# High and low second weights side by side in the result product of a mixture-of-experts kernel

## The chip, the cores and the metric

The kernel runs on one core of a Trainium2 chip. Its time is the device time in microseconds of one execution, and a kernel's time is the median of its runs. Lower is better.

## What is computed

The input `x` has 16 sequences of 512 tokens with 256 features. The block is modulated by a condition `c` and has two halves, both in float32:

```python
x = x + ga * attn(layernorm(x) * (1 + ca) + sa)
h = layernorm(x) * (1 + cb) + sb
scores = softmax(h @ router_w)                 # 8 experts
weights, experts = top_k(scores, 2)
for k in range(2):                             # choice k of every token
    # each expert takes at most 1024 tokens, in order of their number
    y_e = gelu(xe @ w1[e]) @ w2[e]             # 256 -> 1024 -> 256
    out += y * weights[:, k]
x = x + gb * (out + bias)
```

The change touches only the product with `w2[e]` and what is done with its result.

## The kernel before

Every float32 product is made of three passes of TensorE in a reduced float32 format (F32R): each operand is split into a high part, which is the value rounded to F32R, and a low part, which is the rest. The product is high x high + high x low + low x high, all added up in PSUM.

**Front part** (`attend_and_route`, up to about 390 us). It does attention, the second layer norm and the routing, and it scatters each token's row, with its number and shares, into a block list in DRAM (`expert_in`). It also writes `x` with the gated bias to the output. The change does not touch it.

**Expert part** (`experts`). It goes over M = 32 blocks `m` of BLK = 512 rows: 8 experts, K = 2 choices, NB = 2 blocks each, so four blocks (`PER`) share an expert's weights. Each engine has its order of work written out by hand, as a function of its own, and they meet at semaphores that count up.

TensorE (`tensor`) does for each block four quarters q. In each it calls `hidden(m, q)` (L1277 to L1279): two tiles of 128 hidden features, each the sum over C = 2 chunks of three matmuls of 512 columns, so 12 matmuls into `ps_h`. In the first quarter `turn_x(m + 1)` (L1263) follows, with 8 transposes. Then comes `result(m - 1, q)` for the block before: 128 rows of it, summed over FC = 8 chunks of hidden features, three matmuls of 256 columns each (L1291 to L1293), so 24 into `ps_y`. In all three the part of `g` is the stationary operand, whose 128 x 128 tile is loaded ahead of each matmul, and the second weights (`w2_hi`, `w2_lo`, two tiles) stream. `ps_y` has two banks of 512 float32 columns, of which the first 256 are used; call j uses bank j % 2 and so waits (`y_ready`) for VectorE to be through with call j - 2. The results of the last block come in four calls in a row at the end.

ScalarE (`scalar`) makes `g` with gelu from `ps_h` (L1234) and its high part `g_hi` (L1238), the high parts of the turned input (`x_hi`) and of the weights (`w1_top` L1224, `w2_top` L1229).

VectorE (`vector`) makes the low parts: `g_rest` (L1333) for `g_lo`, `x_lo` (L1315), `w1_rest` (L1320), `w2_rest` (L1325). Its `result(m, j)` (L1344) scales a result from PSUM by the token's share and by the gathered gate `gb`, into `y`. After the last quarter of a block, `add_so_far` (L1351) adds to each of four tiles of `y` what the output already has for these tokens. In the last block it follows each result at once. The order within a quarter is `g_rest`, `x_lo` (second quarter), `result`, a weight split (third quarter of two blocks in four), and the four adds behind the fourth quarter.

GpSimd (`gpsimd`) issues the indirect DMAs, four a block of each kind: gates (`gather_gates`, L1173, which waits for `y_ready`), the output so far (`gather_so_far`, L1181) and the scatter of `y` to the output (L1188, which waits for `sum_ready`). In even blocks (m % NB == 0) the gather of the output so far waits until the scatter before it has landed. SP (`sync`) loads blocks and weights.

Of the kernel before, what the change touches and what calls it, by code (L numbers as in the profile page):

```python
# [6 lines left out]
F32 = mybir.dt.float32  # L7
# [1077 lines left out]
def experts(nc, sb, ps, sem, w1, w2, w1_raw, w2_raw, in_blocks, ident, gates_dram, out_flat, ends):  # L1085
    DEEP = 4
    w1_hi = sb("w1_hi", [P, 2, C, F], F32R)
    w1_lo = sb("w1_lo", [P, 2, C, F], F32R)
    w2_hi = sb("w2_hi", [P, 2, FC, D], F32R)
    w2_lo = sb("w2_lo", [P, 2, FC, D], F32R)  # L1090
    xin = sb("xin", [P, 2, J, RW])
    ids = sb("ids", [P, DEEP, J, 2], U32)
    share = sb("share", [P, DEEP, J, K])
# [5 lines left out]
    gb = sb("gb", [P, 2, J, D])  # L1099
    so_far = sb("so_far", [P, 2, J, D])  # L1100
    y = sb("y", [P, 2, J, D])
    ps_x = ps("ps_x", [P, C, BLK])
    ps_h = ps("ps_h", [P, 2, 2, BLK])
    ps_y = ps("ps_y", [P, 2, 512])
# [6 lines left out]
    gb_in = [sem("gb_in0"), sem("gb_in1")]  # L1111
    so_far_in = [sem("so_far_in0"), sem("so_far_in1")]
    y_out = [sem("y_out0"), sem("y_out1")]
    cleared, meta_ready, sum_ready = map(sem, "cleared meta_ready sum_ready".split())
    xT_done, xhi_ready, xlo_ready, h_done, g_ready, ghi_ready, glo_ready, y_done, y_ready = map(
        sem, "xT_done xhi_ready xlo_ready h_done g_ready ghi_ready glo_ready y_done y_ready".split())

# [97 lines left out]
    def scalar(act):  # L1215
        def x_hi(m):
            act.wait_ge(xT_done, m + 1)
            after(act, h_done, PAIRS * (m - 1))
            act.activation(xT_hi[:, m % 2], ps_x[:, :, :], ACT.Copy).then_inc(xhi_ready, 1)

        def w1_top(e):
            after(act, w1_in, 16 * e)
            after(act, h_done, PAIRS * PER * (e - 1))
            act.activation(w1_hi[:, e % 2], w1_raw[:, :, :], ACT.Copy).then_inc(w1hi_ready, 1)  # L1224

        def w2_top(e):
            after(act, w2_in, 16 * e)
            after(act, y_done, J * PER * (e - 1))
            act.activation(w2_hi[:, e % 2], w2_raw[:, :, :], ACT.Copy).then_inc(w2hi_ready, 1)  # L1229

        def gelu(m, q):
            act.wait_ge(h_done, PAIRS * m + q + 1)
            after(act, glo_ready, PAIRS * m + q - 1)
            act.activation(g[:, q % 2], ps_h[:, q % 2], ACT.Gelu_apprx_tanh).then_inc(g_ready, 1)  # L1234
            act.wait_ge(g_ready, PAIRS * m + q + 1)
            if q == 0:
                after(act, y_done, J * (m - 1))
            act.activation(g_hi[:, m % 2, 2 * q:2 * q + 2], g[:, q % 2], ACT.Copy).then_inc(ghi_ready, 1)  # L1238

        act.wait_ge(ends.first_w_in, 32)  # L1240
        front_over(act)
        w1_top(0)
        w2_top(0)
        x_hi(0)
        for m in range(M):
            nxt = m // PER + 1
            for q in range(PAIRS):
                gelu(m, q)
                if q == 1 and m + 1 < M:
                    x_hi(m + 1)  # L1250
                if q == 2 and m % PER == 1 and nxt < E:
                    w1_top(nxt)
                if q == 2 and m % PER == 2 and nxt < E:
                    w2_top(nxt)

    def tensor(pe):
        def turn_x(m):
            pe.wait_ge(xin_in[m % 2], 16 * visits(m))
            after(pe, xhi_ready, m)
            after(pe, xlo_ready, m)  # L1260
            for j in range(J):
                for c in range(C):
                    last = pe.transpose(ps_x[:, c, j * P:(j + 1) * P], xin[:, m % 2, j, c * P:(c + 1) * P],  # L1263
                                        ident[:, :])
            last.then_inc(xT_done, 1)

        def hidden(m, q):
            w, par = m // PER % 2, m % 2
            if q == 0:
                pe.wait_ge(xhi_ready, m + 1)  # L1270
                pe.wait_ge(xlo_ready, m + 1)
            after(pe, g_ready, PAIRS * m + q - 1)
            for f in (2 * q, 2 * q + 1):
                to = ps_h[:, q % 2, f % 2]
                fs = slice(f * P, (f + 1) * P)
                for c in range(C):
                    pe.matmul(to, w1_hi[:, w, c, fs], xT_hi[:, par, c], start=(c == 0), stop=False)  # L1277
                    pe.matmul(to, w1_hi[:, w, c, fs], xT_lo[:, par, c], start=False, stop=False)  # L1278
                    last = pe.matmul(to, w1_lo[:, w, c, fs], xT_hi[:, par, c], start=False, stop=(c == C - 1))  # L1279
            last.then_inc(h_done, 1)  # L1280

        def result(m, j):
            w, par = m // PER % 2, m % 2
            if j == 0:
                pe.wait_ge(ghi_ready, PAIRS * m + PAIRS)
                pe.wait_ge(glo_ready, PAIRS * m + PAIRS)
            after(pe, y_ready, J * m + j - 1)
            to = ps_y[:, j % 2, 0:D]
            rows = slice(j * P, (j + 1) * P)
            for f in range(FC):  # L1290
                pe.matmul(to, g_hi[:, par, f, rows], w2_hi[:, w, f], start=(f == 0), stop=False)  # L1291
                pe.matmul(to, g_hi[:, par, f, rows], w2_lo[:, w, f], start=False, stop=False)  # L1292
                last = pe.matmul(to, g_lo[:, par, f, rows], w2_hi[:, w, f], start=False, stop=(f == FC - 1))  # L1293
            last.then_inc(y_done, 1)

        front_over(pe)
        turn_x(0)
        for m in range(M):
            if m % PER == 0:
                pe.wait_ge(w1lo_ready, m // PER + 1)  # L1300
            if m % PER == 1:
                pe.wait_ge(w2lo_ready, m // PER + 1)
            for q in range(PAIRS):
                hidden(m, q)
                if q == 0 and m + 1 < M:
                    turn_x(m + 1)
                if m > 0:
                    result(m - 1, q)
        for j in range(J):
            result(M - 1, j)  # L1310

    def vector(dve):
# [9 lines left out]

        def w2_rest(e):
            dve.wait_ge(w2hi_ready, e + 1)
            dve.tensor_tensor(w2_lo[:, e % 2], w2_raw[:, :, :], w2_hi[:, e % 2].bitcast(F32),  # L1325
                              ALU.subtract).then_inc(w2lo_ready, 1)

        def g_rest(m, q):
# [7 lines left out]
        def result(m, j):  # L1336
            k = m // NB % K
            dve.wait_ge(y_done, J * m + j + 1)
            if j == 0:
                dve.wait_ge(meta_ready, m + 1)  # L1340
                dve.wait_ge(gb_in[m % 2], 16 * J * visits(m))
                if m > 1:
                    dve.wait_ge(y_out[m % 2], 16 * J * visits(m - 2))
            dve.scalar_tensor_tensor(y[:, m % 2, j], ps_y[:, j % 2, 0:D], share[:, m % DEEP, j, k:k + 1],  # L1344
                                     gb[:, m % 2, j], ALU.mult, ALU.mult).then_inc(y_ready, 1)

        def add_so_far(m, j):
            if j == 0:
                dve.wait_ge(so_far_in[m % 2], 16 * J * visits(m))
            dve.wait_ge(y_ready, J * m + j + 1)  # L1350
            dve.tensor_tensor(y[:, m % 2, j], y[:, m % 2, j], so_far[:, m % 2, j],  # L1351
                              ALU.add).then_inc(sum_ready, 1)

# [46 lines left out]
```

## Time and profile before

| | |
|---|---|
| median of 3 runs | 1172.44 us (1168.78 to 1172.86) |
| the profiled execution's own time | 1164.34 us |
| its span, first to last instruction | 1162.6 us |
| instructions | 19266, of them 7158 matmuls |
| granted TensorE clock over the span | 0.972 |

The profile is of one execution. Its page gives busy time by engine, and further views of the same trace give single stretches: windows (busy time of each engine between two times), waits (who waited for whom), and the timeline (instructions in order of time, with the idle time ahead of each in brackets and what ended it). PE is TensorE, DVE VectorE, ACT ScalarE, POOL GpSimd. The end of a matmul is modelled and overlaps the next, so the distance between starts is what one costs in a row of them.

### The profile page before, as it was taken

To read this page: it belongs to the slowest core of one execution; us is meant where nothing else is said; L and a number is where in the kernel's file an instruction comes from. 1 tells how busy PE (TensorE), PEld (TensorE's weight loads), DVE (VectorE), ACT (ScalarE), POOL (GpSimd) and SP (SyncE) were. 2 spreads that over 40 slices of the span, in tenths; PEclk is the share of its full clock that TensorE was granted. 3 is DMA by queue.
4 is the path that set the end of the run, shared out by engine and by line. 5 is a ranking of instruction groups with operands and counts; after the bars stand their busy time and mean duration, and the time that the engine had idled before them with its cause. 6 is when DMAs were issued, how large, how long until landed. Compare 5 with 4: busy or idle time off the path is not lost.

```text
span 1162.6 us, 19266 instructions
## 1 busy us (share of the span) xinstructions
PE 1101.0 (95%) x7158; PEld 982.3 (84%) x7158; DVE 614.9 (53%) x1519; ACT 557.7 (48%) x901; POOL 623.6 (54%) x661
## 2 busy tenths in 40 slices
PE   6899999999995399999999999999999999999995
PEld 4788888888885389999999999999999999999995
DVE  7478888887876244345434444434444533444332
ACT  4567676776743264345334434434444434533430
POOL 1015354553546723746648557566574574755744
PEclk9999999999995599999999999999999999999998
DMA  8996757767674713324323323432432432322311
GB/s 310 356 315 184 191 165 157 199 152 175 203 147 123 218 51 132 105 86 133 120 80 127 133 78 99 163 101 77 153 119 74 154 100 88 105 78 78 104 56 68
DMA packets 55581, 161.53 MB, mean 139 GB/s; under 512 B 11317, under 2 KB 19976, under 8 KB 53440
## 3 DMA queue, kind: packets, MB, share of 16 engines
q0 software_dynamic: 29184, 83.40, 26.1%
q1 hardware_dynamic: 26304, 76.91, 19.1%
q8 instruction: 57, 0.93, 0.3%
q14 instruction: 36, 0.29, 0.1%
HBM read 101.61 MB, written 67.83 MB: 146 GB/s over the span
## 4 chain that ended last, share of the span: by engine, by line
PE 87%; DVE 8%; issue 2%; DMA 1%; ACT 1%; POOL 0%; SPq 0%; DVEq 0%; POOLq 0%
PE ps_y L1291 11%; PE ps_y L1293 10%; PE ps_y L1292 10%; PE ps_h L1277 10%; PE ps_h L1279 10%; PE ps_h L1278 10%; PE ps_s L673 3%; PE ps_s L705 2%; PE ps_x L1263 2%; DVE x L922 2%; PE ps_kv L630 2%; PE ps_qo L686 2%; PE ps_T L697 2%; PE ps_kv L632 1%; PE ps_kv L631 1%
## 5 line engine op out<-in xcount | busy, mean ns | idle before, releaser
L1333 DVE TENSOR_TENSOR g_lo<-g,g_hi 128x1024 fp32r<-128x1024 f32 x128 | 157.0, 1227 | 412.0 <-ACT g_hi L1238 412.0
L1234 ACT ACTIVATE g<-ps_h 128x1024 f32<-128x1024 f32 x128 | 131.2, 1025 | 414.9 <-PE ps_h L1279 414.9
L1291 PE MATMUL ps_y<-w_hi,g_hi 128*128 128x256 f32 x1024 | 291.8, 285 | 0.7 <-issue 0.7
L1293 PE MATMUL ps_y<-w_hi,g_lo 128*128 128x256 f32 x1024 | 288.7, 282 | 0.0
L1292 PE MATMUL ps_y<-w_lo,g_hi 128*128 128x256 f32 x1024 | 288.1, 281 | 0.0
L1188 POOL DMA_INDIRECT out_dram<-y,ids x128 | 136.6, 1067 | 208.8 <-DVE y L1351 175.0
L382 POOL DMA_INDIRECT expert_in<-h,row x128 | 135.4, 1058 | 162.3 <-DVE h L962 87.7
L1277 PE MATMUL ps_h<-xT_hi,w_hi 128*128 128x512 f32 x512 | 203.4, 397 | 2.5 <-DVE xT_lo L1315 2.5
L1279 PE MATMUL ps_h<-xT_hi,w_lo 128*128 128x512 f32 x512 | 202.9, 396 | 0.0
L1278 PE MATMUL ps_h<-xT_lo,w_hi 128*128 128x512 f32 x512 | 202.3, 395 | 0.0
L1291 PEld LDWEIGHTS ps_y<-w_hi,g_hi 128*128 128x128 f32 x1024 | 193.0, 188 | 4.9 <-issue 0.8
L1292 PEld LDWEIGHTS ps_y<-w_lo,g_hi 128*128 128x128 f32 x1024 | 193.3, 189 | 4.3
L1293 PEld LDWEIGHTS ps_y<-w_hi,g_lo 128*128 128x128 f32 x1024 | 192.8, 188 | 0.0
L1181 POOL DMA_INDIRECT so_far<-out_dram,ids x128 | 146.7, 1146 | 63.1 <-issue 36.7
L1173 POOL DMA_INDIRECT gb<-gates_dram,ids x128 | 154.8, 1209 | 38.5 <-issue 33.8
L1238 ACT ACTIVATE g_hi<-g 128x1024 fp32r<-128x1024 f32 x128 | 135.8, 1061 | 4.1
L1279 PEld LDWEIGHTS ps_h<-xT_hi,w_lo 128*128 128x128 f32 x512 | 96.9, 189 | 22.7
L1277 PEld LDWEIGHTS ps_h<-xT_hi,w_hi 128*128 128x128 f32 x512 | 97.0, 189 | 19.9 <-issue 2.8
L1278 PEld LDWEIGHTS ps_h<-xT_lo,w_hi 128*128 128x128 f32 x512 | 97.3, 190 | 17.2
L1344 DVE SCALAR_TENSOR_TENSOR y<-ps_y,share,gb 128x256 f32<-128x256 f32 x128 | 61.4, 479 | 16.1 <-PE ps_y L1293 16.1
L630 PE MATMUL ps_kv<-wqkv_hi,hT_hi 128*128 128x512 f32 x128 | 55.3, 432 | 7.7 <-DVE kv L876 7.4
L1263 PE MATMUL ps_x<-ident,xin 128*128 128x128 f32 x256 | 34.0, 277 | 21.3 <-DMA xin<-expert_in 21.3
(174 smaller groups left out, 1685.6 us busy)
## 6 DMA issues: line engine op xcount, KB each, us to landing
expert_in<-zeros SPq DMA_DIRECT2D x16, 1040.0 KB, 16.9
xin<-expert_in SPq DMA_DIRECT2D x32, 520.0 KB, 3.6
w_raw<-in_L_ffn_w SPq DMA_DIRECT2D x16, 1024.0 KB, 6.4
xt<-in_L_attn_x SPq DMA_DIRECT2D x16, 512.0 KB, 6.8
xt<-gates_dram POOLq DMA_DIRECT2D x16, 512.0 KB, 9.5
out_dram<-x SPq DMA_DIRECT2D x16, 512.0 KB, 5.0
out_dram<-gates_dram POOLq DMA_DIRECT2D x16, 512.0 KB, 7.6
gates<-gates_dram SPq DMA_DIRECT2D x16, 384.0 KB, 6.4
```

The source lines that it names most:

```text
L382: pool.indirect_dma_start(out=expert_in, out_offset=bass.IndirectOffsetOnAxis(ap=at, axis=0), in_=h2[:, par, j], in_offset=None, bounds_ch ...
L1173: pool.indirect_dma_start(out=gb[:, m % 2, j], out_offset=None, in_=gates_dram, in_offset=index(m, j, SEL)).then_inc(gb_in[m % 2], 16)
L1181: pool.indirect_dma_start(out=so_far[:, m % 2, j], out_offset=None, in_=out_flat, in_offset=index(m, j, TOK), bounds_check=B * T - 1, oob_ ...
L1188: pool.indirect_dma_start(out=out_flat, out_offset=index(m, j, TOK), in_=y[:, m % 2, j], in_offset=None, bounds_check=B * T - 1, oob_is_er ...
L1238: act.activation(g_hi[:, m % 2, 2 * q:2 * q + 2], g[:, q % 2], ACT.Copy).then_inc(ghi_ready, 1)
L1277: pe.matmul(to, w1_hi[:, w, c, fs], xT_hi[:, par, c], start=(c == 0), stop=False)
L1278: pe.matmul(to, w1_hi[:, w, c, fs], xT_lo[:, par, c], start=False, stop=False)
L1279: last = pe.matmul(to, w1_lo[:, w, c, fs], xT_hi[:, par, c], start=False, stop=(c == C - 1))
L1291: pe.matmul(to, g_hi[:, par, f, rows], w2_hi[:, w, f], start=(f == 0), stop=False)
L1292: pe.matmul(to, g_hi[:, par, f, rows], w2_lo[:, w, f], start=False, stop=False)
L1293: last = pe.matmul(to, g_lo[:, par, f, rows], w2_hi[:, w, f], start=False, stop=(f == FC - 1))
L1333: dve.tensor_tensor(g_lo[:, m % 2, 2 * q:2 * q + 2], g[:, q % 2], g_hi[:, m % 2, 2 * q:2 * q + 2].bitcast(F32), ALU.subtract).then_inc(glo ...
```

## The change

The two tiles of second weights become one, `w2_parts`, in which for each chunk the high 256 columns and the low 256 columns lie side by side. ScalarE and VectorE write their part of it in `w2_top` and `w2_rest`. `result` on TensorE issues one matmul of 512 columns, `g_hi` with both parts, which fills a whole bank of `ps_y`: high x high in the first half, high x low in the second. One matmul of 256 columns, `g_lo` with the high weights, adds to the second half. VectorE's `result` scales the second half into a new tile `y_rest`, scales the first half into `y` as before, and adds the two; a new semaphore `whole_ready` tells that the sum is there, and `add_so_far` waits for it in place of `y_ready`.

```diff
@@ -1086,8 +1086,7 @@
     DEEP = 4
     w1_hi = sb("w1_hi", [P, 2, C, F], F32R)
     w1_lo = sb("w1_lo", [P, 2, C, F], F32R)
-    w2_hi = sb("w2_hi", [P, 2, FC, D], F32R)
-    w2_lo = sb("w2_lo", [P, 2, FC, D], F32R)
+    w2_parts = sb("w2_parts", [P, 2, FC, 2, D], F32R)
     xin = sb("xin", [P, 2, J, RW])
     ids = sb("ids", [P, DEEP, J, 2], U32)
     share = sb("share", [P, DEEP, J, K])
@@ -1099,6 +1098,7 @@
     gb = sb("gb", [P, 2, J, D])
     so_far = sb("so_far", [P, 2, J, D])
     y = sb("y", [P, 2, J, D])
+    y_rest = sb("y_rest", [P, 2, D])
     ps_x = ps("ps_x", [P, C, BLK])
     ps_h = ps("ps_h", [P, 2, 2, BLK])
     ps_y = ps("ps_y", [P, 2, 512])
@@ -1111,7 +1111,7 @@
     gb_in = [sem("gb_in0"), sem("gb_in1")]
     so_far_in = [sem("so_far_in0"), sem("so_far_in1")]
     y_out = [sem("y_out0"), sem("y_out1")]
-    cleared, meta_ready, sum_ready = map(sem, "cleared meta_ready sum_ready".split())
+    cleared, meta_ready, whole_ready, sum_ready = map(sem, "cleared meta_ready whole_ready sum_ready".split())
     xT_done, xhi_ready, xlo_ready, h_done, g_ready, ghi_ready, glo_ready, y_done, y_ready = map(
         sem, "xT_done xhi_ready xlo_ready h_done g_ready ghi_ready glo_ready y_done y_ready".split())
 
@@ -1226,7 +1226,7 @@
         def w2_top(e):
             after(act, w2_in, 16 * e)
             after(act, y_done, J * PER * (e - 1))
-            act.activation(w2_hi[:, e % 2], w2_raw[:, :, :], ACT.Copy).then_inc(w2hi_ready, 1)
+            act.activation(w2_parts[:, e % 2, :, 0], w2_raw[:, :, :], ACT.Copy).then_inc(w2hi_ready, 1)
 
         def gelu(m, q):
             act.wait_ge(h_done, PAIRS * m + q + 1)
@@ -1285,12 +1285,13 @@
                 pe.wait_ge(ghi_ready, PAIRS * m + PAIRS)
                 pe.wait_ge(glo_ready, PAIRS * m + PAIRS)
             after(pe, y_ready, J * m + j - 1)
-            to = ps_y[:, j % 2, 0:D]
+            to, to_rest = ps_y[:, j % 2], ps_y[:, j % 2, D:2 * D]
             rows = slice(j * P, (j + 1) * P)
             for f in range(FC):
-                pe.matmul(to, g_hi[:, par, f, rows], w2_hi[:, w, f], start=(f == 0), stop=False)
-                pe.matmul(to, g_hi[:, par, f, rows], w2_lo[:, w, f], start=False, stop=False)
-                last = pe.matmul(to, g_lo[:, par, f, rows], w2_hi[:, w, f], start=False, stop=(f == FC - 1))
+                pe.matmul(to, g_hi[:, par, f, rows], w2_parts[:, w, f].rearrange("p a d -> p (a d)"),
+                          start=(f == 0), stop=False)
+                last = pe.matmul(to_rest, g_lo[:, par, f, rows], w2_parts[:, w, f, 0],
+                                 start=False, stop=(f == FC - 1))
             last.then_inc(y_done, 1)
 
         front_over(pe)
@@ -1322,7 +1323,7 @@
 
         def w2_rest(e):
             dve.wait_ge(w2hi_ready, e + 1)
-            dve.tensor_tensor(w2_lo[:, e % 2], w2_raw[:, :, :], w2_hi[:, e % 2].bitcast(F32),
+            dve.tensor_tensor(w2_parts[:, e % 2, :, 1], w2_raw[:, :, :], w2_parts[:, e % 2, :, 0].bitcast(F32),
                               ALU.subtract).then_inc(w2lo_ready, 1)
 
         def g_rest(m, q):
@@ -1341,13 +1342,17 @@
                 dve.wait_ge(gb_in[m % 2], 16 * J * visits(m))
                 if m > 1:
                     dve.wait_ge(y_out[m % 2], 16 * J * visits(m - 2))
+            dve.scalar_tensor_tensor(y_rest[:, j % 2], ps_y[:, j % 2, D:2 * D], share[:, m % DEEP, j, k:k + 1],
+                                     gb[:, m % 2, j], ALU.mult, ALU.mult)
             dve.scalar_tensor_tensor(y[:, m % 2, j], ps_y[:, j % 2, 0:D], share[:, m % DEEP, j, k:k + 1],
                                      gb[:, m % 2, j], ALU.mult, ALU.mult).then_inc(y_ready, 1)
+            dve.wait_ge(y_ready, J * m + j + 1)
+            dve.tensor_tensor(y[:, m % 2, j], y[:, m % 2, j], y_rest[:, j % 2], ALU.add).then_inc(whole_ready, 1)
 
         def add_so_far(m, j):
             if j == 0:
                 dve.wait_ge(so_far_in[m % 2], 16 * J * visits(m))
-            dve.wait_ge(y_ready, J * m + j + 1)
+            dve.wait_ge(whole_ready, J * m + j + 1)
             dve.tensor_tensor(y[:, m % 2, j], y[:, m % 2, j], so_far[:, m % 2, j],
                               ALU.add).then_inc(sum_ready, 1)
```

## Rows read from the trace of the kernel before

**Rows 1.** The page, part 1: busy us, share of the span, instructions.
```profile
PE 1101.0 (95%) x7158; PEld 982.3 (84%) x7158; DVE 614.9 (53%) x1519; ACT 557.7 (48%) x901; POOL 623.6 (54%) x661
```

**Rows 2.** Windows: us, busy us (instructions) by engine, granted clock, DMA share, GB/s.
```profile
430.00:1130.00 700.00, 700.00 (x4536) 635.60 (x4536) 301.57 (x403) 299.95 (x282) 413.53 (x412) 1.00 0.32 105
```

**Rows 3.** Waits, 420 to 1140: who waited for whom, us in total, times, longest.
```profile
DVE g_lo L1333 <- ACT g_hi L1238: 398.6, 123, 4.5
POOL out_dram L1188 <- DVE y L1351: 174.1, 16, 22.4
...
POOL out_dram L1188 <- DVE y L1344: 0.9, 3, 0.3
```

**Rows 4.** Timeline, TensorE, last block: start us, duration us, instruction.
```profile
1138.43 0.36 PE L1291 MATMUL ps_y<-w_hi,g_hi 128*128 128x256 f32 x1 [0.67 <-issue]
1138.62 0.28 PE L1292 MATMUL ps_y<-w_lo,g_hi 128*128 128x256 f32 x1
...
1149.78 0.28 PE L1293 MATMUL ps_y<-w_hi,g_lo 128*128 128x256 f32 x1
```

**Rows 5.** Timeline, TensorE, in blocks of the steady part.
```profile
508.61 1.03 PE L1263 MATMUL ps_x<-ident,xin 128*128 128x128 f32 x8
509.40 0.36 PE L1291 MATMUL ps_y<-w_hi,g_hi 128*128 128x256 f32 x1
...
512.33 0.39 PE L1277 MATMUL ps_h<-xT_hi,w_hi 128*128 128x512 f32 x1
...
512.79 0.41 PE L1279 MATMUL ps_h<-xT_hi,w_lo 128*128 128x512 f32 x1
513.03 0.40 PE L1277 MATMUL ps_h<-xT_hi,w_hi 128*128 128x512 f32 x1
...
515.12 0.28 PE L1291 MATMUL ps_y<-w_hi,g_hi 128*128 128x256 f32 x1
...
518.00 0.40 PE L1277 MATMUL ps_h<-xT_hi,w_hi 128*128 128x512 f32 x1
...
556.26 0.36 PE L1291 MATMUL ps_y<-w_hi,g_hi 128*128 128x256 f32 x1
...
1094.49 1.04 PE L1263 MATMUL ps_x<-ident,xin 128*128 128x128 f32 x8
```

**Rows 6.** Timeline, VectorE, last block and end.
```profile
1137.10 1.23 DVE L1333 TENSOR_TENSOR g_lo<-g,g_hi 128x1024 fp32r<-128x1024 f32 x1 [4.01 <-ACT g_hi L1238]
1138.24 0.48 DVE L1344 SCALAR_TENSOR_TENSOR y<-ps_y,share,gb 128x256 f32<-128x256 f32 x1
1138.64 1.42 DVE L1351 TENSOR_TENSOR y<-y,so_far 128x256 f32<-128x256 f32 x4
...
1150.10 0.48 DVE L1344 SCALAR_TENSOR_TENSOR y<-ps_y,share,gb 128x256 f32<-128x256 f32 x1 [1.90 <-PE ps_y L1293]
1150.62 0.42 DVE L1351 TENSOR_TENSOR y<-y,so_far 128x256 f32<-128x256 f32 x1
```

**Rows 7.** Timeline, VectorE, the quarter with the split of the second weights.
```profile
546.57 1.23 DVE L1333 TENSOR_TENSOR g_lo<-g,g_hi 128x1024 fp32r<-128x1024 f32 x1 [2.87 <-ACT g_hi L1238]
...
548.37 2.29 DVE L1325 TENSOR_TENSOR w_lo<-w_raw,w_hi 128x2048 fp32r<-128x2048 f32 x1 [0.18 <-ACT w_hi L1229]
552.19 1.23 DVE L1333 TENSOR_TENSOR g_lo<-g,g_hi 128x1024 fp32r<-128x1024 f32 x1 [1.53 <-ACT g_hi L1238]
```

**Rows 8.** Timeline, GpSimd, the last scatters.
```profile
1118.38 1.01 POOL L1188 DMA_INDIRECT out_dram<-y,ids  x1 [10.48 <-DVE y L1351]
...
1149.95 0.97 POOL L1188 DMA_INDIRECT out_dram<-y,ids  x1 [0.30 <-issue]
1151.84 0.97 POOL L1188 DMA_INDIRECT out_dram<-y,ids  x1 [0.92 <-DVE y L1351]
```

**Rows 9.** Timeline, VectorE and GpSimd around 525 us.
```profile
524.95 2.29 DVE L1320 TENSOR_TENSOR w_lo<-w_raw,w_hi 128x2048 fp32r<-128x2048 f32 x1 [0.19 <-ACT w_hi L1224]
...
525.50 2.56 POOL L1173 DMA_INDIRECT gb<-gates_dram,ids  x1 [0.30 <-issue]
```

## The prediction

> **What bounds the kernel now.** I first read the page's busy times: TensorE is busy for 95% of the span [rows 1]. A share over the whole span hides stages, so next comes the table by windows: from 430 to 1130 us TensorE is busy for all 700.00 us, at a granted clock of 1.00 (the 2.4 GHz level), while VectorE has 301.57 us of work, ScalarE 299.95 and GpSimd 413.53 [rows 2]. That is the expert part, the only part the change touches. The table of waits says the same from the other side: VectorE alone waits 398.6 us for the high part of `g`, which ScalarE makes once TensorE is through with it [rows 3], and in the windows' 700 us TensorE has no idle time for anybody [rows 2]. So a microsecond of TensorE's stream is a microsecond of the kernel, and work on the other engines is free as long as nothing in TensorE's path, or behind its end, comes to wait for it.
>
> A busy TensorE says nothing of the cost of one matmul, because matmuls overlap: a 256-column one is drawn as 0.28 us, yet the next starts 0.12 us later. What counts is the distance from start to start, the pitch.
>
> **Pitch of the narrow matmul (256 columns).** In the last block 96 of them stand in a row. From the second (start 1138.62) to the last (1149.78) there are 94 steps: 11.16 / 94 = 0.1187 us [rows 4]. Mid-kernel, a run from 515.12 to 518.00 has 24, so 0.1200 [rows 5]. The longer run weighs more: I take 0.1188.
>
> **Pitch of the wide one (512 columns).** A call of `hidden` is 12 of them: 512.33 to 515.12 gives 0.2325 [rows 5]. Check by the whole block: the transposes of two blocks start at 508.61 and, 25 blocks on, at 1094.49, so 23.44 us a block [rows 5]. A block holds 48 wide ones, 11.16; 8 transposes, 0.79 (508.61 to 509.40); 24 narrow ones behind them, 2.93 (509.40 to 512.33, the first of them slow); and 72 more, 8.55. That makes 23.43. It closes.
>
> **Removed and added on TensorE.** For each of 8 chunks `result` now issues three narrow matmuls (high x high, high x low, low x high), 3 x 0.1188 = 0.3564 us. After the change: one wide and one narrow, 0.2325 + 0.1188 = 0.3513 us. Columns streamed are the same, 768; only one instruction and one weight load in three go. The gain is 5.1 ns a chunk, not a third. There are 32 blocks x 4 calls x 8 chunks = 1024 chunks. One call gives nothing: behind the last one ahead of 1138.43 TensorE stands 0.67 us, until `g_lo` of the last block, started at 1137.10 and lasting 1.23, is done [rows 4, 6], and would only stand longer. So 1016 x 5.1 ns = **5.2 us less**.
>
> No row has a wide and a narrow matmul in turn on every step, so both ends: single wide steps go from 0.23 (two in 0.46, 512.33 to 512.79) to 0.24 (512.79 to 513.03) [rows 5]. With 0.23 the gain is 7.6 ns, 7.7 us in all; with 0.24 it is a loss of 2.4 ns, 2.4 us in all. I keep 0.2325, because where wide meets narrow the rows show nothing special: the first two wide ones behind a narrow run take 0.23 each, and the narrow run between two wide ones takes 24 ordinary steps [rows 5].
>
> The Trainium skill (TensorE: Matmul & The Clock Gate, Back-to-back issue gap) puts the warm gap at N / 2.4 GHz + 2.5 ns. By it a merge would give only the 2.5 ns, 2.5 us in all, and the kernel would end at 1170.8; the trace has 0.1188 where that rule has 0.109 and 0.2325 where it has 0.216, so it does not agree in level.
>
> **Added on VectorE.** Each of 128 calls gains a SCALAR_TENSOR_TENSOR out of PSUM (0.48 us, as L1344) and a TENSOR_TENSOR of 256 columns (0.42, as L1351) [rows 6]: 115 us of busy time. What it adds in line: two independent ones start 0.40 apart (1138.24 to 1138.64), and one add behind its source costs 0.42 + 0.04 = 0.46 (1150.10 + 0.48 to 1150.62) [rows 6]. So 0.86 us a call. Cover: the tightest quarter is the one with the split of the second weights. There VectorE does `g_lo` at 546.57, then a result, the split from 548.37 to 550.66, and then idles 1.53 us to the next `g_lo` [rows 7]. With 0.86 more, of which 0.18 goes into a wait for ScalarE ahead of the split, 0.85 us of idle is left. Quarters with the four running adds have more: these take 1.42 in place of the split's 2.29 [rows 6]. If the cover were gone, a late `g_lo` still has slack: the one of 552.19 to 553.42 is first read by `result` at 556.26, 2.8 us later [rows 5, 7]. So nothing on TensorE's path.
>
> `y_ready` now comes one operation (0.40) later. TensorE waits for it two calls back, and calls are 5.7 us apart (509.40 to 515.12) [rows 5], and GpSimd before the gathers of gates, where all waits of GpSimd for L1344 are 0.9 us [rows 3]. Both cost nothing. The bank is read for 0.88 instead of 0.48 us, inside the same 5.7. The copies of the second weights now write every other stretch of 256 columns, 8 times on ScalarE and 8 on VectorE; no row prices that, and even a doubled 2.29 overruns the 0.85 of idle by 1.4 and stays inside the 2.8. Nothing.
>
> **The end of the kernel is not covered.** The last matmul is followed by L1344 at 1150.10, the add at 1150.62, and the last scatter at 1151.84 [rows 6, 8]. There the 0.86 counts whole: **0.9 us more** (bounds 0.8, as 0.40 + 0.42 without a gap, and 0.98, as 0.48 + 0.46 and rounding).
>
> **A second path to the end runs on GpSimd.** It starts a scatter at 1118.38, released by an add of VectorE after a wait of 10.48, and then VectorE does not hold it again until the scatter of 1149.95, over at 1150.92; with the usual 0.30 between two, the last scatter could start at 1151.22, and starts at 1151.84 [rows 8]. Its start moves with TensorE (5.2 less 0.2) and with the later adds (+0.9), its end likewise, so 0.6 us of slack stay. But it shares something with VectorE: GpSimd's gather that starts at 525.50 takes 2.56 us beside a weight split that runs from 524.95 to 527.24 [rows 9]; the scatters of [rows 8], beside short work, take 1.0. The added add of 0.42 us could hold one GpSimd instruction each by at most that much; eight fall in this stretch, 3.4 us at most, 2.8 over the slack. Expected: overlaps are few (4 x 0.42 of 23.4 us), 0.1 to 0.4 us, inside the slack. Elsewhere GpSimd waits 174.1 us for VectorE in 16 turns, so a delay there is absorbed [rows 3].
>
> The Trainium skill (SBUF — State Buffer, Who interferes with whom) says that a VectorE instruction with two SBUF inputs contends with a GpSimd instruction that reads SBUF, and that the second of them blocks fully. The row at 525.50 agrees. By it the change brings 128 more blockers, and it speaks against the change at the very end only.
>
> **Sum.** 5.2 less, 0.9 more: 4.3 us less. The profiled execution took 1164.34 us (span 1162.6), so it would be 1160.0; the median of the three runs shown is 1172.44, 8.1 higher and outside their spread, and all terms above are of the profiled one. Taken off the median: **1168.1 us**. Faster and slower begin 0.5% away, about what a measurement of this kernel can tell from no change; that is 5.9 us, and the forecast lies just inside it.
>
> **Rivals.**
> A. *More relief.* The transposes have 128 columns, half of the narrow matmul's 256, and still take nearly as long: 0.79 us from the first of 8 to the first matmul behind them, so 0.10 to 0.11 each [rows 5]. That looks like the time of a weight load, and the narrow 0.1188 is near it. If it is the loads that hold it, then one load in three less, with a wide matmul to hide behind, could bring a chunk to 0.2325 + 0.11 = 0.3425. That is 13.9 ns, 14.1 us in all, and 1159.2; half of the relief gives 1166.3, three quarters 1162.7. Against: the narrow run between two wide ones takes 2.88 us, no less than one far from them [rows 4, 5]. Chance 0.13.
> B. *Less.* The merge gives half or less, or GpSimd's path ends last and takes 1.5 to 2.8 back: 1169.5 to 1171.5. For it: the 2.56 of [rows 9]. Chance 0.20.
> C. *Slower.* In the new order the load for a wide matmul must fit behind a narrow one and the wide one slips to 0.24 at each chunk, the upper value seen. Then 2.4 us more on TensorE and 0.9 at the end, 1175.7. It decides from a chunk of 0.3556 us on, 4 ns above my sum. Against: the two wide ones right behind a narrow run take 0.23 [rows 5]. Chance 0.09.
> D. *The change does not do what it says* for time, the pitch being set by columns alone: a gain of 0, and 0.9 us more, 1173.3. Chance 0.05.
>
> **Numbers.** The forecast, from 1165.6 (wide steps of 0.23: 7.7 less, 0.9 more) to 1169.5 (where B begins), has 0.53. Over 0.5% faster: most of A (0.11) and the upper part of the forecast with the scatter of a median of three, whose runs lie 4.1 us apart (0.15): 0.26. Over 0.5% slower: part of C and D, 0.07. The rest, 0.67, is no change. The range of 8 in 10 reaches down over three quarters of A and up over B to D: 1162.0 to 1173.0; what is left out is the rest of A (0.04), C (0.09) and some of D and of the scatter.
>
> **What would show it.** TensorE has 1024 matmuls fewer, a row of 128x512 into `ps_y` and one of 128x256; a block takes 23.27 us in place of 23.44; VectorE has 115 us more work and idles over 0.5 us in the split's quarter; the tail from the last matmul to the last scatter is 0.86 longer. Wrong would be: a block above 23.4 or below 23.1, a wait of TensorE in the steady part, or a last scatter released by GpSimd's own queue.

## The result and the profile after

The changed kernel takes 1158.4 us (median of 11 runs, 1156.1 to 1166.94) where the kernel before takes 1168.67 (11 runs, 1164.69 to 1172.86). The ratio is 0.9939, 95% interval 0.9916 to 0.9963: 0.6% faster, 7.1 us. The forecast was 4.3 us less than 1172.44, so 1168.1, with a range from 1162.0 to 1173.0: the direction held, and the time lies below the range. The profiled execution took 1156.91 us with a span of 1155.2, against 1164.34 and 1162.6 before: 7.4 less.

Single executions differ by some 7 us in what comes ahead of the expert part (its first hidden matmul starts anywhere from 397.7 to 404.9 us in the traces of this study), so below I compare blocks and distances inside the expert part, and use whole times only with their interval.

The page of the changed kernel: busy times and the groups around the change (busy us, mean ns, then idle time ahead of them).

```profile
PE 1093.8 (95%) x6134; PEld 930.3 (81%) x6134; DVE 719.1 (62%) x1775; ACT 557.8 (48%) x901; POOL 622.2 (54%) x661
...
L1291 PE MATMUL ps_y<-w_parts,g_hi 128*128 128x512 f32 x1024 | 365.9, 396 | 0.7 <-issue 0.7
...
L1293 PE MATMUL ps_y<-w_parts,g_lo 128*128 128x256 f32 x1024 | 287.3, 281 | 0.0
```

1024 matmuls are gone (7158 before [rows 1]), and the two groups of narrow ones with them; VectorE has 104 us more, from 614.9 to 719.1. TensorE is still the one that is busy nearly all the time. The windows and the waits of the steady part say that it has not begun to wait for VectorE's new work:

```profile
430.00:1130.00 700.00, 699.35 (x3619) 592.84 (x3618) 402.82 (x649) 303.25 (x285) 416.77 (x417) 1.00 0.32 106
```

```profile
DVE g_lo L1334 <- ACT g_hi L1238: 290.2, 123, 3.6
...
PE ps_y L1291 <- issue: 0.7, 1, 0.7
```

VectorE went from 301.57 to 402.82 us in 700, and its own waiting for `g_hi` shrank from 398.6 to 290.2 us [rows 2, 3]: the new work went into waits. The one wait of TensorE is the 0.7 us ahead of the last block's first call, as before [rows 4].

The timeline of TensorE, to be laid beside [rows 5]:

```profile
507.45 1.03 PE L1263 MATMUL ps_x<-ident,xin 128*128 128x128 f32 x8
508.24 0.47 PE L1291 MATMUL ps_y<-w_parts,g_hi 128*128 128x512 f32 x1
...
511.11 0.39 PE L1277 MATMUL ps_h<-xT_hi,w_hi 128*128 128x512 f32 x1
...
513.89 0.40 PE L1291 MATMUL ps_y<-w_parts,g_hi 128*128 128x512 f32 x1
...
516.68 0.39 PE L1277 MATMUL ps_h<-xT_hi,w_hi 128*128 128x512 f32 x1
...
1086.52 1.03 PE L1263 MATMUL ps_x<-ident,xin 128*128 128x128 f32 x8
```

From the transposes at 507.45 to those at 1086.52 it is 25 blocks, 23.163 us each, where it was 23.44. The call behind the transposes takes 2.87 us (508.24 to 511.11) for 2.93, a plain call 2.79 (513.89 to 516.68) for 2.88, and even the hidden call, which nobody touched, 2.78 (511.11 to 513.89) for 2.79. The first hidden matmul of the expert part starts at 398.13 and the last matmul at 1141.46: 743.33 us, against 397.73 to 1149.78, 752.05, before. That is **8.7 us less**.

The end, VectorE and GpSimd, to be laid beside [rows 6, 8], with the last matmul of all:

```profile
1141.46 0.28 PE L1293 MATMUL ps_y<-w_parts,g_lo 128*128 128x256 f32 x1
```

```profile
1141.78 0.48 DVE L1345 SCALAR_TENSOR_TENSOR y_rest<-ps_y,share,gb 128x256 f32<-128x256 f32 x1 [0.53 <-PE ps_y L1293]
1142.18 0.48 DVE L1347 SCALAR_TENSOR_TENSOR y<-ps_y,share,gb 128x256 f32<-128x256 f32 x1
1142.69 0.42 DVE L1350 TENSOR_TENSOR y<-y,y_rest 128x256 f32<-128x256 f32 x1
1143.15 0.43 DVE L1356 TENSOR_TENSOR y<-y,so_far 128x256 f32<-128x256 f32 x1
```

```profile
1112.43 1.71 POOL L1188 DMA_INDIRECT out_dram<-y,ids  x1 [0.30 <-issue]
...
1141.58 0.97 POOL L1188 DMA_INDIRECT out_dram<-y,ids  x1 [0.30 <-DVE y L1356]
1142.86 1.10 POOL L1188 DMA_INDIRECT out_dram<-y,ids  x1 [0.30 <-issue]
1144.37 0.97 POOL L1188 DMA_INDIRECT out_dram<-y,ids  x1 [0.41 <-issue]
```

From the last matmul to the last scatter it is now 2.91 us (1141.46 to 1144.37), before 2.06 (1149.78 to 1151.84): **0.85 us more**. The expert part also starts 0.4 us later; 8.7 less, 0.85 more and 0.4 more make 7.5 less, and the spans differ by 7.4.

### The profile page after: what moved, and what is told of

It is laid out like the page before. It is cut to its first block, busy times and chain, and to the rows that moved or that the text cites. A ratio compares the mean times of both kernels' runs of the same rounds, so it can differ in the third digit from the quotient of the medians.

```text
span 1155.2 us, 17474 instructions
## 1 busy us (share of the span) xinstructions
PE 1093.8 (95%) x6134; PEld 930.3 (81%) x6134; DVE 719.1 (62%) x1775; ACT 557.8 (48%) x901; POOL 622.2 (54%) x661
## 4 chain that ended last, share of the span: by engine, by line
PE 83%; DVE 8%; issue 3%; POOL 2%; DMA 1%; ACT 1%; SPq 0%; DVEq 0%; POOLq 0%
PE ps_y L1291 19%; PE ps_h L1279 10%; PE ps_h L1277 10%; PE ps_h L1278 10%; PE ps_y L1293 10%; PE ps_s L673 3%; PE ps_s L705 3%; PE ps_x L1263 3%; DVE x L922 2%; PE ps_kv L630 2%; PE ps_T L697 2%; PE ps_qo L686 2%; PE ps_kv L631 2%; PE ps_kv L632 1%; PE ps_qo L647 1%
## 5 line engine op out<-in xcount | busy, mean ns | idle before, releaser
L1291 PE MATMUL ps_y<-w_parts,g_hi 128*128 128x512 f32 x1024 | 365.9, 396 | 0.7 <-issue 0.7
L1293 PE MATMUL ps_y<-w_parts,g_lo 128*128 128x256 f32 x1024 | 287.3, 281 | 0.0
L1188 POOL DMA_INDIRECT out_dram<-y,ids x128 | 141.0, 1101 | 202.4 <-DVE y L1356 168.4
L1291 PEld LDWEIGHTS ps_y<-w_parts,g_hi 128*128 128x128 f32 x1024 | 192.3, 188 | 44.1 <-issue 1.0
L1293 PEld LDWEIGHTS ps_y<-w_parts,g_lo 128*128 128x128 f32 x1024 | 192.4, 188 | 3.8
L1173 POOL DMA_INDIRECT gb<-gates_dram,ids x128 | 147.0, 1148 | 38.5 <-issue 33.8
L1345 DVE SCALAR_TENSOR_TENSOR y_rest<-ps_y,share,gb 128x256 f32<-128x256 f32 x128 | 61.2, 479 | 9.9 <-PE ps_y L1293 9.9
L1350 DVE TENSOR_TENSOR y<-y,y_rest 128x256 f32<-128x256 f32 x128 | 54.8, 428 | 4.4
```

Source lines behind the costliest of these rows:

```text
L1173: pool.indirect_dma_start(out=gb[:, m % 2, j], out_offset=None, in_=gates_dram, in_offset=index(m, j, SEL)).then_inc(gb_in[m % 2], 16)
L1188: pool.indirect_dma_start(out=out_flat, out_offset=index(m, j, TOK), in_=y[:, m % 2, j], in_offset=None, bounds_check=B * T - 1, oob_is_er ...
L1291: pe.matmul(to, g_hi[:, par, f, rows], w2_parts[:, w, f].rearrange("p a d -> p (a d)"), start=(f == 0), stop=False)
L1293: last = pe.matmul(to_rest, g_lo[:, par, f, rows], w2_parts[:, w, f, 0], start=False, stop=(f == FC - 1))
```

## The experiments

What was open is why TensorE's stream became 8.7 us shorter and not 5.2. Two theories. *Sequence*: what a matmul costs depends on which widths stand beside it, so a wide one between narrow ones is cheaper than my sum of two pitches. *Place*: the rest comes from where the operands now lie in SBUF. A third, rival A of the prediction, is *load*: narrow matmuls are held by their weight load, and with fewer loads they are not.

Block lengths below are from the transposes of one block to those of another, 23 to 25 blocks on. For the table at the end I took all start-to-start distances between 430 and 1120 us from each trace. A *plain* call of `result` is one behind a hidden call, a *turned* one stands behind the transposes. Experiments 5 to 10 ran once each, so they are read by their blocks and rows and not by their whole times. All blocks compared here lie in a stretch (430 to 1130 us) with a granted clock of 1.00.

**1. The layout alone.** The new tile stays, everything else is as before the change.

```diff
-                pe.matmul(to, g_hi[...], w2_parts[:, w, f].rearrange("p a d -> p (a d)"), ...)
-                last = pe.matmul(to_rest, g_lo[...], w2_parts[:, w, f, 0], ...)
+                pe.matmul(to, g_hi[...], w2_parts[:, w, f, 0], ...)
+                pe.matmul(to, g_hi[...], w2_parts[:, w, f, 1], ...)
+                last = pe.matmul(to, g_lo[...], w2_parts[:, w, f, 0], ...)
...
-            dve.scalar_tensor_tensor(y_rest[...], ps_y[:, j % 2, D:2 * D], ...)
-            dve.tensor_tensor(y[...], y[...], y_rest[...], ALU.add)
```

> The new tile of second weights alone: three narrow matmuls per chunk again, all into the first half of the bank, and VectorE's work as before the change. Theory 'sequence' (the 2.6 ns a chunk that the prediction lacked come from a wide matmul standing between narrow ones): a block takes 23.44 us and the time is that of before, within 0.1%. Theory 'place' (they come from where the operands now lie in SBUF): a block takes about 23.35 us and the time is 2 to 3 us under before.

```profile
514.57 1.03 PE L1263 MATMUL ps_x<-ident,xin 128*128 128x128 f32 x8
...
1076.97 1.03 PE L1263 MATMUL ps_x<-ident,xin 128*128 128x128 f32 x8
```

24 blocks in 562.40 us: 23.433. The ratio to the kernel before is 0.9996 (0.9976 to 1.0016). *Place* falls, for the whole of what the prediction lacked.

**2. All but the merge.** One wide matmul becomes two narrow ones into the same two halves; VectorE keeps its added work.

```diff
-                pe.matmul(to, g_hi[...], w2_parts[:, w, f].rearrange("p a d -> p (a d)"), ...)
+                pe.matmul(to, g_hi[...], w2_parts[:, w, f, 0], ...)
+                pe.matmul(to_rest, g_hi[...], w2_parts[:, w, f, 1], ...)
```

> The whole change but for the merge: each wide matmul is split into two narrow ones that fill the same two halves; VectorE does its added work. Sequence: block 23.44 us, 0.85 us more from the last matmul to the last scatter, 0.8 to 1.0 us slower than before. Place: block 23.35, some 2 us faster than before. If VectorE's added work costs anything in the steady part, the block is above that of the layout alone.

```profile
512.72 1.03 PE L1263 MATMUL ps_x<-ident,xin 128*128 128x128 f32 x8
...
1075.12 1.03 PE L1263 MATMUL ps_x<-ident,xin 128*128 128x128 f32 x8
...
1153.89 0.28 PE L1293 MATMUL ps_y<-w_parts,g_lo 128*128 128x256 f32 x1
```

```profile
1156.80 0.97 POOL L1188 DMA_INDIRECT out_dram<-y,ids  x1 [0.41 <-issue]
```

The block is 562.40 / 24 = 23.433 us again, and from the last matmul to the last scatter it is 2.91 us. The ratio is 1.001 (0.9989 to 1.0032). So VectorE's 100 us and more of added work cost nothing in the steady part, even on a TensorE stream without the gain, and 0.85 us at the end.

**3. The merge alone.** VectorE scales only the first half, so this kernel leaves the low products out of its output.

```diff
-            dve.scalar_tensor_tensor(y_rest[...], ps_y[:, j % 2, D:2 * D], ...)
...
-            dve.tensor_tensor(y[...], y[...], y_rest[...], ALU.add)
```

> The merged matmul without VectorE's added work; the second half of the bank is never read, so the two low products are left out of the output. All theories: block 23.17 us as after the change, 2.06 us from the last matmul to the last scatter as before it, so 8.2 to 8.6 us under before and 0.8 us under the changed kernel. A block shorter than 23.17 would mean that the added work slows TensorE.

```profile
507.31 1.03 PE L1263 MATMUL ps_x<-ident,xin 128*128 128x128 f32 x8
...
1086.38 1.04 PE L1263 MATMUL ps_x<-ident,xin 128*128 128x128 f32 x8
...
1141.12 0.28 PE L1293 MATMUL ps_y<-w_parts,g_lo 128*128 128x256 f32 x1
```

```profile
1143.17 0.97 POOL L1188 DMA_INDIRECT out_dram<-y,ids  x1 [0.75 <-DVE y L1352]
```

25 blocks in 579.07 us: 23.163, to the last digit that of the changed kernel, and 2.05 us at the end. The ratio is 0.9935 (0.9913 to 0.9958). Experiments 2 and 3 split the change: the merge gives all of the gain, the added work takes only the tail.

**4. The same 16 matmuls in another order:** 8 wide, then 8 narrow.

```diff
             for f in range(FC):
                 pe.matmul(to, g_hi[...], w2_parts[:, w, f].rearrange("p a d -> p (a d)"), ...)
+            for f in range(FC):
                 last = pe.matmul(to_rest, g_lo[...], w2_parts[:, w, f, 0], ...)
```

> The changed kernel with its 16 matmuls of a call in another order: 8 wide ones, then 8 narrow ones. Sequence: a wide one costs 0.2323 among wide ones and a narrow one 0.1188 among narrow ones, so a call takes 2.81 us where it takes 2.79 after the change, a block 23.24 us, and the time is 2.5 us over the changed kernel. If it is only the number of matmuls and weight loads that counts, a block takes 23.17 us and the time is that of the changed kernel.

```profile
511.89 1.03 PE L1263 MATMUL ps_x<-ident,xin 128*128 128x128 f32 x8
512.68 2.10 PE L1291 MATMUL ps_y<-w_parts,g_hi 128*128 128x512 f32 x8
...
515.57 0.39 PE L1277 MATMUL ps_h<-xT_hi,w_hi 128*128 128x512 f32 x1
...
518.35 2.02 PE L1291 MATMUL ps_y<-w_parts,g_hi 128*128 128x512 f32 x8
...
521.16 0.39 PE L1277 MATMUL ps_h<-xT_hi,w_hi 128*128 128x512 f32 x1
...
1092.71 1.04 PE L1263 MATMUL ps_x<-ident,xin 128*128 128x128 f32 x8
```

The block is 580.82 / 25 = 23.233 us, the call 2.81 (518.35 to 521.16), the call behind the transposes 2.89, as *sequence* has it: the order alone, with the same matmuls, moves a block by 0.07 us. This order also changes when the stationary tiles change and which half of the bank is written, and the experiment does not tell these from the widths. The ratio is 0.9958 (0.9937 to 0.9978) against the 0.9939 of the changed kernel; that difference is 2.2 us, what 31 blocks of 0.07 give, though the two intervals overlap.

**5. Pitch by width.** A different width for each of the four calls of a block.

```diff
+                n = (128, 192, 320, 384)[j]
...
+                    last = pe.matmul(ps_y[:, j % 2, 0:n], g_part[...],
+                                     w2_parts[:, w, f].rearrange("p a d -> p (a d)")[:, 0:n], ...)
```

> The pitch by width, measured by itself: the changed kernel, but the four calls of a block stream 128, 192, 320 and 384 columns in all matmuls behind the first of each call (24 in a call). The result products are not computed. With 256 columns at 0.1190 (24 in 2.855) and 512 at 0.2323 between equals, a straight line through both gives 0.0056 + 0.000443 N: 0.062, 0.091, 0.147 and 0.176 us. Theory 'line' (nothing but columns and a fixed 5.6 ns): 320 and 384 lie on it. Theory 'load' (a narrow matmul is held by the weight load): 128 and 192 stand at a floor of 0.11 or more, and 256 lies above a line through 320, 384 and 512 by a few ns.

```profile
624.84 0.28 PE L1296 MATMUL ps_y<-w_parts,g_lo 128*128 128x128 f32 x1
...
627.18 0.27 PE L1296 MATMUL ps_y<-w_parts,g_lo 128*128 128x128 f32 x1
...
630.47 0.27 PE L1296 MATMUL ps_y<-w_parts,g_lo 128*128 128x192 f32 x1
...
632.81 0.27 PE L1296 MATMUL ps_y<-w_parts,g_lo 128*128 128x192 f32 x1
...
636.12 0.31 PE L1296 MATMUL ps_y<-w_parts,g_lo 128*128 128x320 f32 x1
...
639.20 0.31 PE L1296 MATMUL ps_y<-w_parts,g_lo 128*128 128x320 f32 x1
...
642.54 0.34 PE L1296 MATMUL ps_y<-w_parts,g_lo 128*128 128x384 f32 x1
...
646.23 0.34 PE L1296 MATMUL ps_y<-w_parts,g_lo 128*128 128x384 f32 x1
```

Each pair of rows is 21 matmuls apart: 2.34 / 21 = 0.111 us for 128 columns and the same 0.111 for 192, 3.08 / 21 = 0.147 for 320, 3.69 / 21 = 0.176 for 384. So there is a floor of 0.111 that does not depend on the columns. It may be the weight load, the other thing that each matmul has; no run here shows it. But 256 columns stand above it. The line through 320 (0.1467) and 512 (0.2323) gives 0.1182 for 256; the trace of before has 0.1190. So what holds 128 and 192 columns at the floor holds the narrow matmul by under 1 ns, not by the 9 ns on which rival A rested.

**6. Wide, narrow, narrow, wide.**

```diff
-                pe.matmul(to, g_hi[...], w2_parts[:, w, f].rearrange("p a d -> p (a d)"), ...)
-                last = pe.matmul(to_rest, g_lo[...], w2_parts[:, w, f, 0], ...)
+                wide = lambda: pe.matmul(to, g_hi[...], ...)
+                narrow = lambda: pe.matmul(to_rest, g_lo[...], ...)
+                for one in (wide, narrow) if f % 2 == 0 else (narrow, wide):
+                    last = one()
```

> The changed kernel with wide, narrow, narrow, wide in turn, so that half of the narrow ones stand beside a narrow one. If what the order gives grows with the number of changes between wide and narrow, a block lies half way between strict turns (23.16 us) and 8 wide then 8 narrow (23.24): 23.20. If a wide one ahead of each narrow one is what counts, it is 23.24; if order mattered only by its extremes, 23.16.

```profile
509.74 1.03 PE L1263 MATMUL ps_x<-ident,xin 128*128 128x128 f32 x8
...
1090.66 1.04 PE L1263 MATMUL ps_x<-ident,xin 128*128 128x128 f32 x8
```

580.92 / 25 = 23.237 us. The mean of the plain calls lies half way (2.799 between 2.794 and 2.805), but the call behind the transposes (2.912) and the hidden calls (2.784) lose that again. So the number of changes between wide and narrow does not give the length of a block. 23.24 is what the second reading gave, that a wide one must stand ahead of each narrow one; experiment 7 tests it.

**7. Narrow first from the second chunk on.** As experiment 6, with `(wide, narrow) if f == 0 else (narrow, wide)`.

> The changed kernel with the two matmuls of a chunk exchanged from the second chunk on: wide, narrow, narrow, wide, narrow, wide and so on, so a call ends with a wide one beside the wide ones of the next hidden call. One pair of narrow ones stands together in each call. If the strict turn within the call is what gives 23.16 us a block, this costs little and a block takes 23.17 to 23.19. If the gain is an accident of one sequence and of where it starts, the block can land anywhere from 23.16 to 23.24, and the hidden calls, whose own 12 matmuls are the same in all kernels, show another length than the 2.780 us of the changed kernel.

```profile
507.70 1.04 PE L1263 MATMUL ps_x<-ident,xin 128*128 128x128 f32 x8
...
1088.27 1.04 PE L1263 MATMUL ps_x<-ident,xin 128*128 128x128 f32 x8
```

580.57 / 25 = 23.223 us, near the grouped order, and hidden calls of 2.786 for 2.780, though seven of the eight narrow ones of a call have a wide one ahead. So that reading of experiment 6 falls too. The strict turn loses most of its advantage when its phase is changed. My first guess for this kernel was wrong, the second holds: the last 0.07 us belong to one sequence, not to turns as such.

**8. The stationary tile.** The kernel before, with its second and third matmul exchanged, so that `g_hi` is not loaded twice in a row.

> The kernel before with the second and third matmul of each chunk exchanged, so that the same stationary tile is never loaded twice in a row. All widths in a row are as before, so by the theory 'sequence of widths' a block stays 23.44 us and the two levels of a call (2.845 and 2.875) stay. If the repeated stationary tile were what merging saves, a block would change by over 0.05 us.

```profile
512.11 1.03 PE L1263 MATMUL ps_x<-ident,xin 128*128 128x128 f32 x8
...
1097.99 1.03 PE L1263 MATMUL ps_x<-ident,xin 128*128 128x128 f32 x8
```

585.88 us for 25 blocks, 23.435: no change. That the same tile was loaded twice in a row is not what merging saves.

**9. A wait already met**, ahead of seven chunks of each call of the changed kernel.

```diff
             for f in range(FC):
+                if f:
+                    pe.wait_ge(ghi_ready, PAIRS * m + PAIRS)
```

> The changed kernel with a wait that is already met ahead of each chunk but the first: seven more instructions a call in TensorE's queue, no more matmuls. If the fixed part of the pitch (5.6 ns) lies in the taking of instructions, each wait costs some ns: 28 in a block, 0.1 us or more, block 23.27 or above. If TensorE's queue runs ahead of the array, a met wait costs nothing and a block stays 23.16 us.

```profile
514.03 1.03 PE L1263 MATMUL ps_x<-ident,xin 128*128 128x128 f32 x8
...
1093.09 1.04 PE L1263 MATMUL ps_x<-ident,xin 128*128 128x128 f32 x8
```

579.06 us for 25 blocks, 23.162: 28 waits a block cost nothing. But the page of this run counts 17474 instructions, and so does that of the changed kernel: the added waits became conditions of the weight loads that follow them and not the instructions of their own that the expectation counted on. So this says nothing on whether the taking of instructions from the queue is part of the pitch; that stays untested.

**10. The last call as before the change:** 24 narrow matmuls into the first half, one scaling.

```diff
+                if J * m + j == J * M - 1:
+                    ...
+                    continue
...
+            whole = J * m + j == J * M - 1
+            if not whole:
+                dve.scalar_tensor_tensor(y_rest[...], ...)
```

> The changed kernel, but the very last call is done as before the change: 24 narrow matmuls into the first half, and VectorE scales once. If VectorE's three operations set the end, the last scatter starts 0.8 us sooner behind the last matmul: 2.1 us for 2.9. If GpSimd's own queue is by now as late (in the changed kernel it was free 0.11 us before the last scatter began, with the usual 0.30 between two), the last scatter is released by its own queue and no more than 0.1 to 0.2 us come back.

```profile
1146.05 0.28 PE L1295 MATMUL ps_y<-w_parts,g_lo 128*128 128x256 f32 x1
```

```profile
1148.46 0.98 POOL L1188 DMA_INDIRECT out_dram<-y,ids  x1 [0.30 <-issue]
```

2.41 us from the last matmul to the last scatter for 2.91: 0.5 came back, more than the 0.1 to 0.2 that GpSimd's queue seemed to leave and less than VectorE's 0.8. The scatter starts 0.30 behind the one before it, so now GpSimd's own queue ends the kernel. That it could start so early is in part chance: the scatter ahead of it starts 0.9 us behind the last matmul here, and 1.4 in the trace of the changed kernel. In the trace of experiment 9, whose code at the end is that of the changed kernel, it is 0.95 as well, so where that queue stands varies between executions. With the queue as late as in the changed kernel's trace, 0.1 to 0.2 would have come back, an estimate from these rows. This version was not timed against the changed kernel.

All levels side by side, mean start-to-start distances in us over 89 to 91 plain, 29 turned and 117 to 120 hidden calls:

```
sequence of a call                plain   behind      hidden   block
                                  call    transposes  call
24 narrow (before; 1, 2 and 8)    2.855   2.929       2.787    23.44
8 wide, 8 narrow (4)              2.805   2.900       2.782    23.23
wide, narrow in turn (after; 3, 9) 2.794  2.873       2.780    23.16
wide, narrow, narrow, wide (6)    2.799   2.912       2.784    23.24
narrow first (7)                  2.800   2.889       2.786    23.22
```

Kernels with the same sequence of widths agree to a few nanoseconds a block, whatever the layout, the waits and VectorE's load; kernels with another sequence do not.

A mean hides one thing. In the kernel before, the 24 narrow matmuls of a call are always the same, and yet 59 plain calls take 2.84 to 2.845 us and 30 take 2.877; the call at 515.12 of [rows 5] is one of the long ones, and the one behind it is short:

```profile
520.79 0.28 PE L1291 MATMUL ps_y<-w_hi,g_hi 128*128 128x256 f32 x1
...
523.63 0.39 PE L1277 MATMUL ps_h<-xT_hi,w_hi 128*128 128x512 f32 x1
```

In grouped order all 90 take 2.805, in strict turn 75 take 2.79 and 15 take 2.80, and in experiment 6 they stand at three levels, 2.783, 2.799 and 2.816. So the order inside a call does not fix its length alone; what stood ahead of it counts as well, by about 1%.

## Why the prediction was wrong, step by step

- **What bounds it**: right. TensorE's stream decides, and the work on VectorE is free (experiments 2 and 3).
- **Pitches, and the gain of 5.1 ns a chunk**: this is the step that failed. The term was forecast at 5.2 us and measured 8.7. Three parts, per block. The plain and turned calls in grouped order, where each width stands among its like, gain 3 x 0.050 + 0.029 = 0.179 us, where 32 x 5.1 ns is 0.163: that difference is in the pitches I read: the means of the steady part are 2.855 / 24 = 0.1190 and, between equals, 0.2323, which give 5.7 ns and not 5.1, or 0.18 a block. The two readings of the narrow pitch that the prediction weighed, 0.1187 and 0.1200, lie at the two levels at which calls stand (2.845 / 24 = 0.1185 and 2.877 / 24 = 0.1199). The hidden calls gain 4 x 0.005 to 0.008 = 0.02 to 0.03, a term that I did not have: I took the matmuls beside the change as fixed. And the strict turn gives another 0.07 over the grouped order (experiment 4). Together 0.27 a block (23.44 to 23.16, forecast 23.27), 8.4 us in 31 blocks, and the last block's calls give the rest.
- **"Where wide meets narrow the rows show nothing special"**: too little evidence. A single border in a row of equals does not show what a stream of borders does. The block-by-block check closed, but it checked only sums of runs of equals.
- **The bound of 7.7 us** for that term, from single steps of 0.23, was exceeded by 1.0.
- **VectorE's 0.86 a call, and no cost in the steady part**: right. In the quarter with the weight split the rows are

```profile
547.38 2.28 DVE L1326 TENSOR_TENSOR w_parts<-w_raw,w_parts 128x2048 fp32r<-128x2048 f32 x1
550.56 1.23 DVE L1334 TENSOR_TENSOR g_lo<-g,g_hi 128x1024 fp32r<-128x1024 f32 x1 [0.90 <-ACT g_hi L1238]
```

  with 0.90 us of idle left, forecast 0.85 [rows 7]. ScalarE's and VectorE's writes with gaps cost nothing to see: VectorE's split takes 2.28 us for 2.29, ScalarE's copy 1.90 as before.
- **The end, 0.9 us more**: right, 0.85, and it is the whole of the added work (experiment 2).
- **GpSimd's path**: forecast to keep 0.6 us of slack less 0.1 to 0.4. It kept 0.11 (0.41 of idle ahead of the last scatter, of which 0.30 is the usual distance), below that range. The row of the last scatter names "issue", but VectorE released it: it starts 0.79 us behind the end of VectorE's last add (1143.58), as it starts 0.80 behind it before the change. In the trace of experiment 9 the queue stands earlier, the row names VectorE, and the distance from the last matmul (1148.48) is 2.91 again:

```profile
1151.39 0.97 POOL L1188 DMA_INDIRECT out_dram<-y,ids  x1 [0.99 <-DVE y L1358]
```

  The scatter at 1142.86 starts inside an add that runs from 1142.69 to 1143.11, and takes 1.10 where its neighbour takes 0.97. The Trainium skill (SBUF — State Buffer, Who interferes with whom) says that a VectorE instruction with two SBUF inputs contends with a GpSimd instruction that reads SBUF; the trace agrees, with 0.13 us longer where 0.25 of the add was left. The 1.71 at 1112.43 starts inside a `g_lo` with 0.84 left, and is 0.7 longer; such a `g_lo` was there before the change, but the scatters now meet it at another point.
- **The page's pitch**: by the Trainium skill (TensorE: Matmul & The Clock Gate, Back-to-back issue gap), N / 2.4 GHz + 2.5 ns, which the page calls the gap of a single matmul, merging would have given 2.5 us. Measured was over three times that, in the streams of this kernel.
- **Rivals**: C (a wide matmul slips to 0.24) and D (nothing but columns) did not happen. A named more gain than forecast, and more gain came, but not by its mechanism: by experiment 5 the floor is under 1 ns of the narrow pitch, not 9. B's second half, GpSimd, came within 0.11 us.
- **The time itself**: 9.7 us off. 2.8 are the gain (7.1 by the ratio for 4.3). 3.8 are the base: three runs gave 1172.44 for the kernel before, eleven 1168.67. The remaining 3.1 lie between the ratio and the plain medians, whose runs scatter by 8 to 11 us. Taken off 1168.67, the same 4.3 us would have given 1164.4 and a range down to 1158.2, which just holds the 1158.4: the mis-sized term alone did not take the time out of the range, the high median of three did the rest. For the profiled execution the prediction said 1160.0, and it took 1156.91.

**What stays open** is why the sequence sets the pitch. Shown is that the order of the matmuls does, and that VectorE's added work has no part in it (2, 3). In the stream of 24 narrow matmuls neither the place of the tiles (1), nor the half of the bank (2), nor which tile is stationary (8) moves a block; whether they matter between the mixed orders was not tested by itself. The floor of experiment 5 is at most a small part. Whether the number of instructions taken is a part is untested. A rule that gives 23.16 for one order and 23.24 for another was not found.

## What to carry to other kernels

Merging two narrow matmuls with the same stationary tile into one wide one saved 6 to 8 ns of the 0.24 us of the two here, and not half of anything: with the columns unchanged, it was 0.6% of this kernel. The price was paid on an engine with idle time, and was free except at the very end, where the added operations counted whole; look there, and at the queue that ends second. When a term is a difference of two pitches, an error of 1% in each is half of the term: take means over the steady part, look whether single calls stand at several levels, and expect the matmuls beside the change to move as well.

## What the runs showed of the hardware

- Runs of equal matmuls, each with its own load of a stationary tile (before and experiment 5): 0.111 us for 128 and for 192 columns, 0.119 for 256, 0.147 for 320, 0.176 for 384, 0.232 for 512, all at a granted clock of 1.00 (the 2.4 GHz level). Between 128 and 192 columns the width made no difference.
- The order of wide and narrow matmuls alone moves a block by 0.3% (23.16 to 23.24 us), and kernels with the same order repeat it within 0.01 us, with and without VectorE's added work.
- The same 24 narrow matmuls take 2.84 or 2.88 us, by what stood ahead of them in the kernel before.
- A hidden call of 12 wide matmuls takes 2.780 to 2.787 us in the mean, depending on the order in the calls of `result` beside it.
- A semaphore wait that is already met costs TensorE's stream nothing, 28 times a block; it rides on the weight load behind it and adds no instruction.
- A GpSimd scatter that starts inside a VectorE instruction with two SBUF inputs takes longer, by 0.13 us with 0.25 of that left and by 0.7 with 0.84 left.
